# A selective-scan step on Trainium2: the last token tile of the scan's input is scaled by a TensorE product with a diagonal matrix

**Profile.** How to read it: one execution, slowest core, us unless ns; L and a number is a source line. 1 busy time by engine, 2 the same in 40 slices (tenths; PEclk the granted TensorE clock), 3 DMA queues, 4 the chain that set the end, 5 groups by cost and what they waited for, 6 DMA issues and landing times.

```text
span 919.7 us, 13954 instructions
## 1 busy us (share of the span) xinstructions
PE 638.5 (69%) x4284; PEld 511.1 (56%) x4285; DVE 698.1 (76%) x1727; ACT 558.0 (61%) x1172; POOL 457.6 (50%) x312
## 2 busy tenths in 40 slices
PE   3897116864999687878878787878799971168600
PEld 3786006862443377767767667767677760068500
DVE  7785883446947799999999999999987768844311
ACT  1565401333768999999999999999555535023200
POOL 4000005737400199898989889898610000057474
PEclk9899556996999889999999999999999995569955
DMA  8000301432100123333333333333400003014332
GB/s 227 10 1 1 92 0 47 105 75 55 35 2 7 38 91 101 95 104 100 104 96 103 98 99 103 97 102 121 141 1 1 1 1 92 0 44 103 81 100 80
DMA packets 61925, 63.33 MB, mean 69 GB/s; under 512 B 9096, under 2 KB 42699, under 8 KB 61867
## 3 DMA queue, kind: packets, MB, share of 16 engines
q1 hardware_dynamic: 57322, 53.30, 20.1%
q0 software_dynamic: 4544, 9.32, 4.7%
HBM read 50.92 MB, written 11.67 MB: 68 GB/s over the span
## 4 chain that ended last, share of the span: by engine, by line
DVE 28%; PE 26%; ACT 24%; POOL 12%; issue 7%; DMA 3%; DVEq 0%; POOLq 0%; SPq 0%; ACTq 0%
ACT work L800 12%; DVE work L1278 12%; POOL work L584 7%; ACT wfold L783 5%; POOL r_zs L589 5%; DVE work L1012 4%; ACT dBuT L783 4%; PE bank L1740 3%; PE bank L1578 2%; PE bank L1569 2%; PE decay_ps L1607 1%; DMA work<-normed_rows,source 1%; PE decay_ps L1590 1%; PE bank L1728 1%; PE decay_ps L1728 1%
## 5 line engine op out<-in xcount | busy, mean ns | idle before, releaser
L1278 DVE TENSOR_TENSOR_SCAN work<-work,decay_ps 128x1024 f32<-128x1024 f32 x128 | 292.5, 2286 | 2.2 <-PE decay_ps L1644 2.2
L610 POOL TENSOR_TENSOR work<-work,C_bc 128x1024 f32<-128x1024 f32 x86 | 204.2, 2375 | 21.0 <-DVE work L1278 20.8
L584 POOL DMA_INDIRECT work<-normed_rows,source x78 | 74.8, 959 | 272.8 <-DVE source L1112 249.1
L800 ACT ACTIVATE work<-r_delta,Aneg 128x510 f32<-128x510 f32 x256 | 170.1, 713 | 9.3 <-DVE work L1278 6.8
L1657 PE MATMUL bank<-ident,work 128*128 128x128 f32 x1024 | 133.7, 274 | 0.1
L1657 PEld LDWEIGHTS bank<-ident,work 128*128 128x128 f32 x1024 | 116.8, 142 | 0.3 <-POOL work L610 0.3
L610 POOL TENSOR_TENSOR work<-work,win_s 128x1024 f32<-128x1024 f32 x42 | 99.8, 2375 | 10.9 <-DVE work L1278 10.9
L1644 PE MATMUL decay_ps<-ident,dBuT 128*128 128x128 f32 x512 | 69.5, 280 | 34.7 <-DVE dBuT L1268 34.5
L1644 PE MATMUL decay_ps<-ident,wfold 128*128 128x128 f32 x512 | 71.0, 284 | 31.7 <-DVE wfold L1268 23.8
L691 ACT ACTIVATE work<-bank 128x256 f32<-128x256 f32 x78 | 29.9, 383 | 91.7 <-PE bank L1517 88.6
L783 ACT ACTIVATE wfold<-duT,B_T 128x256 f32<-128x256 f32 x192 | 82.8, 494 | 0.1
(11 more groups left out here) (271 smaller groups left out, 1284.5 us busy)
## 6 DMA issues: line engine op xcount, KB each, us to landing
C_bc<-routed_out SPq DMA_DIRECT2D x86, 256.0 KB, 3.2
win_s<-routed_out SPq DMA_DIRECT2D x42, 256.0 KB, 3.1
routed_out<-work SPq DMA_DIRECT2D x26, 192.0 KB
normed_rows<-r_zs SPq DMA_DIRECT2D x2, 2048.0 KB, 9.0
X<-in_L_attn_a_input_data SPq DMA_DIRECT2D x4, 512.0 KB, 5.8
r_du<-in_L_ffn_W SPq DMA_DIRECT2D x2, 1024.0 KB, 7.1
r_du<-in_L_ffn_W SPq DMA_DIRECT2D x4, 512.0 KB, 8.8
out<-X SPq DMA_DIRECT2D x8, 256.0 KB, 2.3
```

The source lines that it names most:

```text
L584: pool.indirect_dma_start(out=xin[:, i % 2, s, :], out_offset=None, in_=normed_rows, in_offset=bass.IndirectOffsetOnAxis(ap=source[:, k:k ...
L610: pool.tensor_tensor(h[:, m % 4], h[:, m % 4], col(C_bc[m % 3]).broadcast_to([P, NB, G]), ALU.mult).then_inc(c_hC, 1)
L800: last = A(o, d, ACT.Exp, scale=Aneg[:, b, n:n + 1])
L1278: V.tensor_tensor_scan(h[:, m % 4].rearrange("p b t -> p (b t)"), decay[:, m % 2].rearrange("p b t -> p (b t)"), decay_ps[:, m % 2].rearra ...
```

**Starting point.**

| what | us |
|---|---|
| median of 3 runs | 919.95 (919.1 to 920.12) |
| the profiled execution, its own time | 921.77 |
| its span, first to last instruction | 919.7 |
| DVE busy | 698.1 (76%) |
| PE, PEld busy | 638.5 (69%), 511.1 (56%) |
| ACT busy | 558.0 (61%) |
| POOL busy | 457.6 (50%) |
| DVE scans (L1278), 128 of them | 292.5 |

**Computes.**

```
delta   = softplus(dt @ w_dt + b_dt)            # 256 channels
A       = -exp(A_log)                           # 16 states n
deltaA  = exp(delta[..., None] * A)
deltaBu = delta[..., None] * Bc[:, :, None, :] * xm[..., None]
h = deltaA * h + deltaBu                        # over the 256 tokens of a sequence
y = (h * c[:, None, :]).sum(-1)                 # over the 16 states
```

**Patch.** DVE no longer scales the last row tile. ACT copies that tile too, once in a group, unscaled, into row 3 of `dBuT[g % 2]` (one buffer for the 16 steps of group g). In each step DVE scales an identity (turned once into PSUM bank 2 by PE) by the column of B into a 128x128 diagonal, `diagB`; PE then makes tile 3 of the scan's input by two products with that diagonal, in the place of two transposes. `diagB` lies in `resets`, a mask of the routing, so POOL writes `resets` again behind the scan. The turns of the row tiles move from n = 9, 11, 13, 15 to n = 8, 10, 12, 14, all through bank 3.

```diff
+        diagB = resets[:, :, :].rearrange("p e j -> p (e j)").rearrange("p (s t) -> p s t", s=2)
...
-        DU_TURNS = (9, 11, 13, 15)
+        DU_TURNS = (8, 10, 12, 14)
...
             pool.wait_ge(c_dBu, STEPS)
+            ch.link(pool.memset(resets[:, :, :], 1.0))
+            ch.link(pool.memset(resets[:, :, 0:1], 0.0))
+            pool.sem_inc(s_const, 1)
...
@@ ACT @@
             def turned_du(g, k):
                 act.wait_ge(c_uT_ps, g * GT + (k + 1))
-                A(duT[:, g % 2, k], bank[3][:, 0:DI], ACT.Copy).then_inc(c_uT, 1)
+                if k == GT - 1:
+                    if g > 1:
+                        act.wait_ge(c_dBu, (g - 1) * N)
+                    A(dBuT[g % 2][:, k, :], bank[3][:, 0:DI], ACT.Copy).then_inc(c_uT, 1)
+                else:
+                    A(duT[:, g % 2, k], bank[3][:, 0:DI], ACT.Copy).then_inc(c_uT, 1)
...
+            turned_du(0, GT - 1)
             act.wait_ge(m_bt, NG)
             for m in range(STEPS):
...
-                if g + 1 < NG and n in DU_TURNS[0:GT - 1]:
+                if g + 1 < NG and n in DU_TURNS:
                     turned_du(g + 1, DU_TURNS.index(n))
...
+                dve.wait_ge(s_const, n + 1)
                 dve.wait_ge(f.counts, DIGITS + 1)
                 ch.link(totals_scan())
...
@@ DVE @@
             def scaled_last(m):
-                if n == 0:
-                    dve.wait_ge(c_uT_ps, (g + 1) * GT)
-                V.tensor_scalar(dBuT[m % 2][:, GT - 1, :], bank[2][:, 0:DI],
+                if m == 0:
+                    dve.wait_ge(m_bt_ps, NG + 1)
+                V.tensor_scalar(diagB[:, m % 2], bank[2][:, 0:P],
                                 B_T[:, g * GT + GT - 1, n:n + 1], None, ALU.mult).then_inc(c_scaled_last, 1)
...
@@ PE @@
             def turned_du(g, k):
                 pe_.wait_ge(m_du, g + 1)
-                if k == GT - 1:
-                    pe_.wait_ge(c_scaled_last, g * N)
-                elif k > 0:
-                    pe_.wait_ge(c_uT, g * (GT - 1) + k)
+                if k > 0:
+                    pe_.wait_ge(c_uT, g * GT + k)
...
-                    last = tr(bank[2 if k == GT - 1 else 3][:, b * P:(b + 1) * P],
+                    last = tr(bank[3][:, b * P:(b + 1) * P],
                               du[:, b, g * G + k * P:g * G + (k + 1) * P], ident[:, :])
...
@@ PE @@
             def turned_dBu(m):
-                for k in range(GT):
+                g = m // N
+                for k in range(GT - 1):
                     for b in range(NB):
-                        last = tr(decay_ps[:, m % 2, b, k * P:(k + 1) * P], dBuT[m % 2][:, k, b * P:(b + 1) * P],
-                                  ident[:, :])
+                        tr(decay_ps[:, m % 2, b, k * P:(k + 1) * P], dBuT[m % 2][:, k, b * P:(b + 1) * P],
+                           ident[:, :])
+                if m % N == 0:
+                    pe_.wait_ge(c_uT, (g + 1) * GT)
+                for b in range(NB):
+                    last = mm(decay_ps[:, m % 2, b, G - P:G], dBuT[g % 2][:, GT - 1, b * P:(b + 1) * P],
+                              diagB[:, m % 2], start=True, stop=True)
                 last.then_inc(c_dBu, 1)
...
+            turned_du(0, GT - 1)
             pe_.wait_ge(m_bt, NG)
-            turned_du(0, GT - 1)
+            tr(bank[2][:, 0:P], ident[:, :], ident[:, :]).then_inc(m_bt_ps, 1)
             for m in range(STEPS + SUM_LAG):
```

More of the change, by code:

```diff
@@ L780, in scaled @@
                 if n == 0:
-                    act.wait_ge(c_uT, (g + 1) * (GT - 1))
+                    act.wait_ge(c_uT, g * GT + GT - 1)
                 for k in range(GT - 1):
@@ L1665, in y_of @@
                 if b == 0:
-                    pe_.wait_ge(c_uT, (GT - 1) * min(g + 2, NG))
+                    pe_.wait_ge(c_uT, GT * min(g + 2, NG))
                 else:
```

**Forecast.** DVE set the 42.30 us group; ACT was to become the bound. Six groups saving 8.0, plus 0.9 before and 1.25 behind them, less 0.3, gave 9.9 us: median 919.95 to 910.1, range 907.1 to 914.5.

**Outcome.**

| | before | after |
|---|---|---|
| median, us | 919.65 (4 runs, 919.1 to 920.12) | 910.59 (4 runs, 909.1 to 910.8) |
| profiled execution, its own time | 921.77 | 910.72 |
| its span | 919.7 | 908.7 |
| start of the first scan to start of the last | 319.37 to 654.02: 334.65 | 318.77 to 642.31: 323.54 |

The account below looks back on a forecast made before the run.

Parts of the forecast that it names:

- DVE's term: DVE's scaling in each scan step: 128 wide in place of 256 saves 0.138 us, step 2.57 to 2.43, group 40.1.
- ACT as the new bound, 40.71: ACT in each group of 16 steps: a fourth copy makes its sum 40.71 us, above DVE's 40.1.
- PE's term: PE in each step: two products in place of two transposes add 0.26 us; its group grows to 34.8, no bound.
- The rival that let a product take as long as four transposes: PE's products add 0.62 us a step; ACT idles 0.97, a group is 41.68, the time 915.0; chance 0.15.
- The chain: PE delays scan 5, thus scan 7, whose buffer ACT needs at step 9: ACT idles 0.26, a group is 40.97 us.
- T: The start of PE's transposes for step 4 of a group when ACT is late, right behind ACT's scaled tiles.
- The start: First steps of the scan stage, PE at 0.50 of its clock: steps 0 to 4 lose about 0.4 us instead of gaining.
- The sum's first part: Saving up to the first T: 16 steps of 0.138 = 2.2, less 0.4 and 0.9 of DVE waiting: 0.9 us.
- The edge at `turned_y`: At n = 2 `turned_y` starts right when PE's sums end; 0.05 us a group charged, 0.3 in all.
- The total: Whole kernel: a saving of 9.9 us, all in the scan stage, median 910.1 us; what follows the stage only moved.
- What was to lie under cover: POOL's 2.34 us, its `resets` writes in 20.39 idle, C's loads, and row-tile turns with a whole step of room: no cost.

Follow-up runs that it names:

- experiment 1: The changed kernel with DVE scaling 256 columns of bank 2 in place of 128; 919.98 us beside 919.74 for the kernel before, ratio 1.0005.
- experiments 3: The changed kernel without ACT's copy of tile 3 for groups 2 to 7, which use the tile of groups 0 and 1; 908.68 us.
- experiment 12: The changed kernel with a group's fourth copy (tile 3, n = 14) made by DVE in place of ACT; 907.35 us, ratio 0.9878 to the kernel before.
- experiment 2: The changed kernel with the two products replaced by two transposes of the unscaled tile, so tile 3 lacks the factor B; 909.14 us.
- experiment 4: The changed kernel with the row tiles turned at n = 9, 11, 13, 15 as before the change; 911.28 us.
- Experiments 6 and 7: The kernel before and the changed kernel, unaltered, each profiled a second time; 920.37 and 911.36 us.
- 11: The changed kernel with y_of and gated at n = 5 and 7 and row tiles turned at n = 9, 11, 13, 15; 913.17 us.
- experiment 8: The changed kernel with tile 2 also made by two products with a diagonal, which ACT makes from the identity; 912.09 us.
- 5: The changed kernel with its two products put between the transposes, so PE changes kind four times a step, not twice; 911.96 us.

**Why the prediction was right.**

**DVE's term.** 0.138 a step was taken from the slope over the width; 468 - 323 = 0.145 was measured in duration, and steps of 2.43 to 2.44. Right, and experiment 1 shows that it is the whole of the gain.

**ACT as the new bound, 40.71.** Right: experiments 3 and 12 take one copy of 0.26 from ACT and the group falls by 0.26 and 0.27; experiment 2 leaves ACT's work as it is and takes its wait away, and the group is 40.78, 0.07 from the sum.

**PE's term.** 0.26 a step was foretold from the output projection's records; the two products take 0.45 where two transposes took 0.2, so 0.24. The rival that let a product take as long as four transposes is refuted: a product is 0.22, about twice a transpose. The Trainium skill's factor of four ("TensorE: Matmul & The Clock Gate", Terms) does not hold for these 128x128 pieces.

**The chain.** Worked out before: scan 5 at T + 4.70 and a group of 40.97. Measured: T + 4.63 and 41.00. The wait at scan 5 was put at 0.3 and is 0.24. ACT was to reach the exponentials of step 9 at T + 12.21 and to wait for the end of scan 7 at T + 12.43, 0.26 idle in round figures; it could have started at T + 12.20, scan 7 ended at T + 12.38, and ACT lost 0.22. This is the mechanism and not only the number, and experiment 4 lengthens that wait by the 0.26 worked out beforehand.

**The start.** This term failed. It said that steps 0 to 4 lose 0.4 to the low clock in place of gaining; they gained their 0.13 to 0.14 each (steps of 2.44 in place of 2.57), as the clock rose about 9 us earlier than in the profile that I read. Experiments 6 and 7 show that this moment differs from run to run, so a wait of 0.4 in one profile should not have been taken for a fixed cost. Where the clock rose for good only behind 324 us, the start of the changed code did lose something: 0.30 in experiment 2, 0.15 in 3 and 4, 0.25 in 11.

**The sum's first part.** It was 0.9: of the 20 steps up to scan 4 of group 1 only 16 were let gain, and 0.4 was taken off. Without the failed term it is 0.9 + 0.4 + 4 x 0.138 = 1.85. In the second profiles, both without a wait at the fifth scan, that stretch is 49.55 in place of 51.39, 1.84 less.

**The edge at `turned_y`.** 0.05 a group was charged, 0.3 in all, for a wait of `turned_y` for the sums. There is none: it starts 1.19 behind the three scaled tiles ahead of it (567.21 to 568.40), as whatever follows three such tiles without a wait. Yet the six groups gave 7.77, which is 8.0 less most of that charge, because ACT's own sum is 0.07 above 40.71. Here one small error stood in for another.

**The total.** The stage is 11.1 shorter in the first pair of profiles, whose kernel before had the wait of 0.4 at the fifth scan, and 10.7 in the second (334.25 to 323.56), where I had 9.9. Term by term, cut at scan 4 of a group, the second pair has 1.84 up to group 1, 7.77 for the six groups and 1.08 behind them, where I had 0.9, 7.7 and 1.25. That the median moved by 9.1, or 9.7 by the ratio, is nearer to my number than to the stage's. This agreement is partly luck: about 1 us of the stage's gain is not found in the medians. Behind the start of the last scan the two pairs of profiles took 265.7 and 266.2 us before, 266.4 and 266.7 after, so 0.5 to 0.7 may have gone there; but the profiles of the other experiments lie between 265.9 and 266.5 there, that with the wide diagonal at 266.1, so this needn't be the change. The rest lies within what the part ahead of the stage varies by: the two pairs' spans differ by 11.0 and 9.1. It is not settled.

**What was to lie under cover.** It did: POOL wrote `resets` in 0.32 and 0.11 us and was then idle for 20.03, no row has a wait for C's loads, and PEclk is 1.00 in the groups. The turned tiles had less room than the whole step that I gave them: the one at n = 8 came 0.13 late, under ACT's wait for scan 7.

**What to carry to other kernels.**

When the bound moves from one engine to another, write the start-to-start sum of each engine over a whole period, lumps included; the gain ends at the second largest sum, plus the little that lumps cost where buffers let nobody run ahead. A unit of work given to the engine with idle time is free as long as its waits are longer than it (0.33 against 0.82 in experiment 12), and a saving on the new bound can come back at once as a wait for a third engine whose lumps no longer fit (experiment 8). Read such effects from the distance between repeated instructions in the profile: 0.26 us a period was plain there, while the times of the runs could hardly tell the 1.6 us that six periods of it make.

**What the runs showed that I had not expected.**

**The clock's rise.** PE went from the 1.2 GHz level to the 2.4 GHz level at about 329.9 and 319.8 us in two runs of one and the same kernel, and fell back once for 3.4 us in the second. Over all the profiles here it rose for good between 317.4 and 330.0. While it is low, eight transposes take about 1.6 us of weight loads in place of 0.82, and one of the first scans comes 0.15 to 0.4 late in five of the six profiles in which the clock rose for good behind 324 us (in the sixth, the second of the kernel before, none does). Where it rose for good before 322 none is over 0.1 late. The kernel before, first profile, PEclk 0.50:

```profile
319.40 1.57 PEld L1644 LDWEIGHTS decay_ps<-ident,dBuT 128*128 128x128 f32 x8 [0.64 <-ACT dBuT L783]
```

**The work ahead of the stage varies.** Up to the first scan the kernels do nearly the same work (the changed ones copy one tile more and turn an identity), yet it started between 317.40 and 321.33 us:

```profile
317.40 2.29 DVE L1291 TENSOR_TENSOR_SCAN work<-work,decay_ps 128x1024 f32<-128x1024 f32 x1 [2.86 <-PE decay_ps L1664]
```

```profile
321.33 2.29 DVE L1289 TENSOR_TENSOR_SCAN work<-work,decay_ps 128x1024 f32<-128x1024 f32 x1 [2.86 <-PE decay_ps L1659]
```

That is 3.9 us, 0.4% of the time, more than the effects of experiments 2 to 5. Why it differs was not followed up.
